# Folding the first group norm's scale into the weights in a kernel of two linear-attention blocks

## The diff under test

With s and b the scale and offset of the first norm in each channel, xn = s * x + b. The new kernel never forms `xn`:

- `x` itself is split into `x_hi` (ScalarE) and `x_lo` (GpSimd, one chunk on VectorE) as each chunk lands; the vectors are loaded from ScalarE's queue.
- The K and V weights are multiplied by s as they are rounded (ScalarE) and as the low part is taken (VectorE). In K the offset is the same at all positions, so the softmax drops it; in V it is a small product `cv`, added to the attention output.
- K's second half is done head half by head half; the transposes of exp(K) lie between pairs of V products. The products of `m` are reordered, and `m` has a bank for each quarter.
- `m` is scaled by s and gets the identity added on its diagonal quarters (`m_diag`), so that the y products contain `x`. The offset of y is m @ b, four small products with `m_raw`, added to the bias.
- The statistics of `y` are taken from PSUM, where the bias is not in yet; the bias enters the moments and the shift. ScalarE copies `y` out without the bias, and `out_base` gives it back at the end.
- The second block's weights are rounded after the transposed K is copied. The constant products are 10, 5 and 3 in place of 5, 6 and 6.

Declarations and renamed operands are left out where the lines are cut.

```diff
+        cv_ps = lambda h: psum[:, 7, h * D:(h + 1) * D]
+        attq_ps = lambda h: psum[:, 2 * h, 0:C]
+        m_ps = lambda oh, c: psum[:, 6 - 2 * oh + c, 0:P]
+        y_bias_ps = lambda oh: psum[:, 7, oh:oh + 1]
...
-        WARM_STATS, WARM_X, WARM_Y = 5, 6, 6
+        WARM_STATS, WARM_X, WARM_Y = 10, 5, 3
...
-            sp.dma_start(vecs[:, :, :], vectors).then_inc(vecs_loaded, 16)
...
+            def k0(h, j, c, w_part, x_part, start=False):
+                return pe.matmul(k0_bank(h, j), lhsT=w_part[:, c, tile(h)], rhs=x_part[:, c, chunk(j)],
+                                 start=start, stop=c == CH - 1 and w_part is w0_lo)
             def k0_first_half():
-                for j in range(NJ):
-                    pe.wait_ge(xn_hi_ready[j], 1)
+                pe.wait_ge(k_hi_ready, 1)
+                for j in range(NJ):
+                    pe.wait_ge(x_hi_ready[0][j], 1)
                     for h in range(CH):
-                        pe.matmul(k0_bank(h, j), lhsT=w0_hi[:, 0, tile(h)], rhs=xn_hi[:, 0, chunk(j)], start=True, stop=False)
-                    if j == 0:
-                        group_average(X, 1)
-                pe.wait_ge(w0_lo_ready, 1)
-                for j in range(NJ):
+                        k0(h, j, 0, w0_hi, x_hi, start=True)
+                group_average(X, 1)
+                for j in range(NJ):
+                    pe.wait_ge(x_lo_ready[0][j], 1)
                     for h in range(CH):
-                        pe.matmul(k0_bank(h, j), lhsT=w0_lo[:, 0, tile(h)], rhs=xn_hi[:, 0, chunk(j)], start=False, stop=False)
...
+                        k0(h, j, 0, w0_hi, x_lo)
+                pe.wait_ge(k_lo_ready, 1)
+                for j in range(NJ):
+                    for h in range(CH):
+                        k0(h, j, 0, w0_lo, x_hi)
...
+            def k0_second_half(h):
+                for j in range(NJ):
+                    pe.wait_ge(x_hi_ready[1][j], 1)
+                    k0(h, j, 1, w0_hi, x_hi)
+                for j in range(NJ):
+                    pe.wait_ge(x_lo_ready[1][j], 1)
+                    k0(h, j, 1, w0_hi, x_lo)
+                pe.wait_ge(k_lo_ready, 2)
+                for j in range(NJ):
+                    mm = k0(h, j, 1, w0_lo, x_hi)
+                mm.then_inc(k0_mm, 1)
...
+            def value_offset():
...
                 for h in range(CH):
...
+                        offset = gn_off[:, X, c:c + 1].broadcast_to([P, D])
+                        for b in range(HB):
+                            mm = pe.matmul(cv_ps(h)[head(b), :], lhsT=offset, rhs=w0[:, c, C + h * P + b * D:C + h * P + (b + 1) * D],
+                                           start=c == 0, stop=c == CH - 1, tile_position=(0, b * D), skip_group_check=True)
+                mm.then_inc(cv_mm, 1)
...
+            pe.wait_ge(k_hi_ready, 2)
+            k0_second_half(0)
+            k0_second_half(1)
+            value_offset()
+            pe.wait_ge(v_hi_ready, CH)
+            pe.wait_ge(v_lo_ready, CH)
+            v0_pair(0)
+            v0_pair(1)
...
-            for h in range(CH):
-                pe.wait_ge(k0_exp_ready, h + 1)
-                for t in range(NT):
-                    mm = pe.transpose(k0t_bank(h, t), k0_exp[:, h, tile(t)], ident[:, :])
-                    if t % TJ == TJ - 1:
-                        mm.then_inc(k0t_mm, 1)
...
+            transpose_k0(0)
+            v0_pair(2)
+            transpose_k0(1)
+            pe.wait_ge(cv_ready, 1)
+            v0_pair(3)
...
+                pe.wait_ge(attq_ready, h + 1)
...
+                    mm = pe.matmul(m_ps(oh, c), lhsT=attq[:, h, tile(c)], rhs=p0[:, h, tile(oh)], start=h == 0, stop=h == CH - 1)
+                    if h == CH - 1:
+                        mm.then_inc(m_mm, 1)
...
+            attention(0, range(NT - 2))
+            attention(1, range(NT - 2))
+            attention(0, range(NT - 2, NT)).then_inc(att_mm, 1)
+            attention(1, range(NT - 2, NT - 1))
+            pe.wait_ge(w0q_loaded, 16)
+            attention_query(0)
+            attention(1, range(NT - 1, NT)).then_inc(att_mm, 1)
+            pe.wait_ge(p0_loaded, 16)
+            m(0, 0)
+            attention_query(1)
+            m(0, 1)
+            for oh in range(CH):
+                m(1, oh)
...
+                    if first and j == 0:
+                        pe.wait_ge(m_hi_ready, 2 * h + (1 if c != h else 2))
+                    if last and j == 0:
+                        pe.wait_ge(m_lo_ready, 2 * h + (1 if c != h else 2))
...
-            attention(0, range(NT)).then_inc(att_mm, 1)
-            attention(1, range(NT)).then_inc(att_mm, 1)
-            pe.wait_ge(w0q_loaded, 16)
-            for h in range(CH):
-                attention_query(h)
-            pe.wait_ge(p0_loaded, 16)
-            pe.wait_ge(attq_ready, 1)
-            for oh in range(CH):
-                m(0, oh)
-                pe.wait_ge(attq_ready, 2)
-                m(1, oh).then_inc(m_mm, 1)
...
+            def y_offset():
+                pe.wait_ge(m_raw_ready, CH)
+                for oh in range(CH):
+                    for c in range(CH):
+                        mm = pe.matmul(y_bias_ps(oh), lhsT=m_raw[:, c, tile(oh)], rhs=gn_off[:, X, c:c + 1], start=c == 0, stop=c == CH - 1)
+                mm.then_inc(y_bias_mm, 1)
...
+            y_block(0, 0)
+            y_block(0, 1)
+            y_offset()
+            y_block(1, 0)
+            average_eps(Y, 0)
+            y(1, 1, m_hi, x_hi, True, False)
+            y(1, 1, m_hi, x_lo, False, False)
+            group_average(Y, 0)
+            y(1, 1, m_lo, x_hi, False, True).then_inc(y_mm, 1)
...
+                if s != X:
+                    dve.tensor_tensor(mean, mean, bias(s, c), ALU.add).then_inc(gn_stats[s][c], 1)
...
+                if s != X:
+                    dve.scalar_tensor_tensor(shift, neg, bias(s, c), col(V_GW + s, c), ALU.add, ALU.mult).then_inc(gn_shift_ready[s][c], 1)
...
             def x_low(c, j):
-                low_part(c, j, xn_lo, xn, xn_ready, xn_hi, xn_hi_ready, xn_lo_ready)
+                dve.wait_ge(x_hi_ready[c][j], 1)
+                dve.tensor_tensor(x_lo[:, c, chunk(j)], xs[:, c, chunk(j)], x_hi[:, c, chunk(j)].bitcast(F32), ALU.subtract).then_inc(x_lo_ready[c][j], 1)
+            def w0_low(c, cols, hi_ready, done):
+                dve.wait_ge(hi_ready, c + 1)
+                dve.scalar_tensor_tensor(w0_lo[:, c, cols], w0[:, c, cols], gn_scale[:, X, c:c + 1], w0_hi[:, c, cols].bitcast(F32),
+                                         ALU.mult, ALU.subtract).then_inc(done, 1)
...
@@ -549,70 +609,90 @@
             group_variance(X, 0)
             x_statistics(1, 1)
             affine(X, 0)
-            normalise(X, 0, 0, xn_hi, xs, xn_hi_ready)
             aggregate(X, 1)
             moments(X, 1)
-            normalise(X, 0, 0, xn, xs, xn_ready)
+            w0_low(0, k_cols, k_hi_ready, k_lo_ready)
             group_variance(X, 1)
-            x_low(0, 0)
+            x_low(1, 1)
             affine(X, 1)
-            normalise(X, 1, 0, xn_hi, xs, xn_hi_ready)
-            x_low(0, 1)
-            normalise(X, 1, 0, xn, xs, xn_ready)
-            for j in range(NJ):
-                x_low(1, j)
+            w0_low(1, k_cols, k_hi_ready, k_lo_ready)
+            for c in range(CH):
+                w0_low(c, v_cols, v_hi_ready, v_lo_ready)
...
+            dve.wait_ge(cv_mm, 1)
+            dve.tensor_copy(cv[:, :, :].rearrange("p h d -> p (h d)"), psum[:, 7, 0:CH * D]).then_inc(cv_ready, 1)
             for p in range(NT // 2):
...
+                dve.scalar_tensor_tensor(att[:, h, :], att_ps(h), k0_rsum[:, h:h + 1], cv[:, h, :], ALU.mult, ALU.add).then_inc(att_ready, 1)
...
+            def m_diagonal(oh):
+                dve.wait_ge(m_mm, CH * oh + oh + 1)
+                dve.scalar_tensor_tensor(m_diag[:, oh, :], m_ps(oh, oh), gn_scale[:, X, oh:oh + 1], ident[:, :], ALU.mult, ALU.add).then_inc(m_diag_ready, 1)
+            def m_low(oh):
+                c = 1 - oh
+                dve.wait_ge(m_hi_ready, 2 * oh + 1)
+                dve.scalar_tensor_tensor(m_lo[:, c, tile(oh)], m_ps(oh, c), gn_scale[:, X, c:c + 1], m_hi[:, c, tile(oh)].bitcast(F32),
+                                         ALU.mult, ALU.subtract).then_inc(m_lo_ready, 1)
+                dve.wait_ge(m_hi_ready, 2 * oh + 2)
+                dve.tensor_tensor(m_lo[:, oh, tile(oh)], m_diag[:, oh, :], m_hi[:, oh, tile(oh)].bitcast(F32), ALU.subtract).then_inc(m_lo_ready, 1)
...
-                dve.scalar_tensor_tensor(ys[:, h, chunk(j)], y_bank(h, j), col(V_B0, h), xs[:, h, chunk(j)], ALU.add, ALU.add).then_inc(y_ready, 1)
...
-                statistics(Y, h, j, ys[:, h, chunk(j)])
...
+                statistics(Y, h, j, y_bank(h, j))
...
+            for j in range(NJ):
+                y_statistics(0, j)
+            dve.wait_ge(y_bias_mm, 1)
```

(154 more changed lines are left out.)

97 lines of the change are left out of this document (36 added, 61 removed).

## What the kernel has to compute

```python
# block 1: 32 groups, 8 heads of 32 channels
xn  = group_norm(x, 32) * gn_w + gn_b
q, k, v = split(qkv_w @ xn)
k   = softmax(k, over the 1024 positions)
y   = x + proj_w @ concat_heads((k @ v.T).T @ q) + proj_b
# block 2: 8 groups, 8 heads
yn  = group_norm(y, 8) * gn1_w + gn1_b
q, k, v = split(w_qkv @ yn)
q   = softmax(q, over positions)
k   = softmax(k, over the 32 channels of a head)
o   = w_out @ concat_heads((k @ v.T).T @ q) + b_out
out = y + group_norm(o, 8) * gn2_w + gn2_b
```

## The kernel as it stood

| | us |
|---|---|
| time, median of 3 runs | 83.19 (83.18 to 83.64) |
| span of the profiled execution | 81.6 (cores: 78.6 to 81.6) |
| TensorE busy | 63.9 (78%) |
| VectorE busy | 53.7 (66%) |
| ScalarE busy | 28.1 (34%) |
| GpSimd busy | 23.6 (29%) |

### One profiled run, no edit

One profiled execution on the slowest core, in us unless ns is written; L12 is line 12 of the kernel. 1 busy time (PEld: TensorE's weight loads), 2 busy tenths in 40 slices (PEclk: granted clock), 3 DMA queues, 4 the chain that ended last, 5 costly groups with the idle time before them and its releaser, 6 DMA issues.

```text
span 81.6 us, 1526 instructions; the slowest of 8 cores (78.6 to 81.6 us)
## 1 busy us (share of the span) xinstructions
PE 63.9 (78%) x618; PEld 53.9 (66%) x618; DVE 53.7 (66%) x122; ACT 28.1 (34%) x49; POOL 23.6 (29%) x37
## 2 busy tenths in 40 slices
PE   0876959483599999999999999999999789981000
PEld 0866835341499999597888799799998365761000
DVE  0326497999594333434969966699899891697930
ACT  6000092950046008211005105129994803003820
POOL 6400238989200000000001602001976640003700
PEclk9999999999555799999999999999999999999555
DMA  0998996000000000000000000000000000000165
GB/s 23 259 175 152 334 330 269 4 0 0 0 0 8 0 0 0 8 4 0 0 0 0 0 8 0 0 0 0 0 0 8 0 0 8 0 0 0 70 259 185
DMA packets 2166, 4.29 MB, mean 53 GB/s; under 512 B 368, under 2 KB 368, under 8 KB 2160
## 3 DMA queue, kind: packets, MB, share of 16 engines
q1 hardware_dynamic: 2160, 4.20, 17.3%
HBM read 3.15 MB, written 1.05 MB: 52 GB/s over the span
## 4 chain that ended last, share of the span: by engine, by line
PE 53%; DVE 20%; DMA 8%; issue 6%; POOL 3%; ACT 3%; SPq 2%; DVEq 0%; POOLq 0%
PE psum L393 15%; PE psum L259 10%; DMA vecs<-vectors 8%; PE psum L343 6%; DVE xn_lo L533 4%; DVE gn_raw L489 3%; PE psum L299 3%; PE psum L369 3%; PE psum L324 2%; PE psum L382 2%; PE psum L306 2%; PE psum L290 2%; SPq L192 2%; PE psum L414 2%; POOL gn_rstd L807 2%
## 5 line engine op out<-in xcount | busy, mean ns | idle before, releaser
L807 POOL TENSOR_TENSOR gn_rstd<-gn_var,half_neg 128x1 f32<-128x1 f32 x6 | 3.8, 625 | 39.5 <-DVE gn_var L507 39.5
L393 PE MATMUL psum<-w_hi,yn_hi 128*128 128x256 f32 x32 | 9.3, 292 | 0.0
L393 PE MATMUL psum<-w_lo,yn_hi 128*128 128x256 f32 x32 | 9.0, 280 | 0.0
L393 PE MATMUL psum<-w_hi,yn_lo 128*128 128x256 f32 x32 | 9.0, 280 | 0.0
L222 PE MATMUL psum<-avg_x 128*128 128x128 f32 x34 | 6.9, 378 | 0.0
L222 PEld LDWEIGHTS psum<-avg_x 128*128 128x128 f32 x34 | 6.4, 283 | 0.1
L533 DVE TENSOR_TENSOR xn_lo<-xn,xn_hi 128x512 fp32r<-128x512 f32 x4 | 6.3, 1594 | 0.1
L393 PEld LDWEIGHTS psum<-w_hi,yn_hi 128*128 128x128 f32 x32 | 6.0, 188 | 0.2
L393 PEld LDWEIGHTS psum<-w_lo,yn_hi 128*128 128x128 f32 x32 | 6.0, 188 | 0.0
L393 PEld LDWEIGHTS psum<-w_hi,yn_lo 128*128 128x128 f32 x32 | 6.0, 188 | 0.0
L489 DVE BATCH_NORM_STATS2 gn_raw<-xs 128x6 f32<-128x512 f32 x4 | 2.8, 689 | 4.9 <-DMA xs<-x 4.9
(11 more groups left out here) (126 smaller groups left out, 165.3 us busy)
## 6 DMA issues: line engine op xcount, KB each, us to landing
xs<-x SPq DMA_DIRECT2D x4, 256.0 KB, 4.4
out<-result SPq DMA_DIRECT2D x4, 256.0 KB, 2.3
w<-w_qkv SPq DMA_DIRECT2D x1, 768.0 KB, 8.9
w<-w_kv SPq DMA_DIRECT2D x2, 256.0 KB, 7.2
w0q<-w_q SPq DMA_DIRECT2D x1, 256.0 KB, 7.5
p<-w_proj SPq DMA_DIRECT2D x1, 256.0 KB, 7.9
wo<-w_out SPq DMA_DIRECT2D x1, 256.0 KB, 8.1
vecs<-vectors SPq DMA_DIRECT2D x1, 8.0 KB, 6.5
```

Source lines behind the costliest of these rows:

```text
L393: mm = pe.matmul(kv_bank(g, t), lhsT=y_part[:, c, tile(t)], rhs=w_part[:, c, g * KV:(g + 1) * KV], start=c == 0 and t % 2 == 0 and y_part ...
L807: pool.tensor_tensor(gn_rstd[:, s, c:c + 1], gn_var[:, s, c:c + 1], half_neg[:, :], ALU.pow).then_inc(gn_rstd_ready[s][c], 1)
```

## Timing with the edit

Change in run time: -1.2%.

| | before | after |
|---|---|---|
| time, median of 20 runs | 83.42 us (82.99 to 84.42) | 82.74 us (81.63 to 84.03) |
| ratio to before | | 0.988, 95% interval 0.985 to 0.991 |
| span of the profiled execution | 81.6 us | 81.5 us (cores: 78.6 to 81.5) |
| TensorE, VectorE, ScalarE busy | 63.9, 53.7, 28.1 us | 65.9, 47.1, 31.9 us |

The change made the kernel 1.2% faster, where 8% was forecast.

The account below looks back on a forecast made before the run. The prediction took TensorE's wait for VectorE until V starts as the bound. Its terms, -5.4 for V's start, -2.3 for V's products and +0.7 behind V, sum to -7.0, so 83.19 becomes 76.2 us, range 74.6 to 78.6.

Parts of the forecast that it names:

- The small products and their outputs behind V: From V's end to y: the path had 6.3 us, transposes only move, and the additions cost 0.7 us in the sum.
- the wait that bounded the kernel: Ahead of V, TensorE waits for VectorE; removing this moves V's start from 22.64 to about 17.2 us, 5.4 us gained.
- The constant products: Ahead of K: ten in place of five take 5.0 us from 3.2 on, 2.48 us for five.
- its 24 products: In K, 24 products of 512 columns cost 0.235 us each at full clock, so 5.6 us.
- step 2: In V, 48 products at full clock cost 0.117 us each, so 5.6 us, 2.3 less than 7.88.
- GpSimd as a risk: Milder loss, no size given: its low parts delay rstd, or its later splitting of block 2's weights slows VectorE.
- the diagonal: Between V's end and y, adding the identity to m costs about 0.4 us.
- The offset product: Between V's end and y, it adds 0.1 to 0.3 us.
- Statistics from PSUM: Between y and block 2, they gain little, since most of the 7.57 us is TensorE's own 24 products.
- block 2 stays: Block 2 is bound by TensorE, so its time does not change.
- The strongest way to slower: Half clock through K and V after a denser start adds 11.2 us, giving 87.4 us; slower at all had chance 0.03.

## Afterwards

### Why the prediction was wrong

The forecast was 76.2 us, 7.0 us under before. The kernel came out at 82.74 us against 83.42, ratio 0.988 (0.985 to 0.991). The direction was right and the size was not.

**The main cause.** The small products and their outputs behind V, which the change reorders and adds to, give back 3.5 us where 0.7 was forecast. The change does remove the wait that bounded the kernel: on the three cores whose K ran at full pace V starts at 18.1 to 18.6 us, where on the three cores that never lost their clock before it started at 21.6 to 22.2. But from the first attention product to the first y product the kernel took 4.4 us before and 6.9 after, and from y to block 2 it took 7.8 and now 8.8. On the slowest core of each profile the sum is: V's start -1.6, V with the transposes -2.1, attention to y +2.5, y to block 2 +1.0, together -0.2 us, as block 2's start shows (44.36 and 44.15 us). In a second profile of the changed kernel, with fewer cores at a low clock, V's start is -3.6 and the other three are as good as unchanged, together -2.15 us (42.21 for 44.36). So the +3.5 behind V is in both, and V's start, forecast at -5.4, is the other miss. Experiments show what 2.1 of the +2.5 is. With TensorE's already fulfilled waits left out it fell by 0.8 us, and the kernel took 80.64 us, 0.969 of before (0.963 to 0.974). With the old order of query and output products it fell by 1.3 us, and the kernel took 80.67 us, 0.967 (0.957 to 0.976). In a kernel with both of these and the two edits told below it was 4.8 us. That kernel, which also has the scale freed from GpSimd and TensorE's idle gap filled, took 78.52 us, 0.942 of before (0.938 to 0.947), where the changed kernel on the same chip took 82.04. The last 0.4 us is TensorE's idle time for VectorE's attention output, since both halves' attention sums now close at the very end; this is read from the trace, no run took it out.

Step by step:

1. *Removing the wait on the last low part lets V start at 17.2 us.* The mechanism was right, the size was not: 18.1 to 18.6 us at full pace, 19.3 by the median of the profile after, 20.8 on the slowest core. The forecast had K start at 10.9 us and V 6.3 behind it. K started at 11.0 to 11.6 at full pace, which is near by luck, since two wrong terms nearly cancel. The constant products were priced at 2.48 us for five, as they took in the first microseconds; behind ten others the five took 1.36 us, and TensorE was free at 9.1 and not 10.9. What came last was the scale, on seven of eight cores. GpSimd's subtraction of a low part of x (9.73 to 10.99 us) held VectorE's one-column product to 1.14 us instead of 0.15. From K to V it was 7.0 us at full pace and not 6.3: K spanned 6.6 us with the averaging, where its 24 products alone were priced at 5.6, and TensorE idled 0.36 us in it for the second half's scaled weights, which came at 14.7 and not at 14; then came the small offset products (0.39). On the slowest core the half clock of step 2 added 2.1 us. The prediction named GpSimd as a risk, but by way of rstd, not of the scale. With that subtraction moved to VectorE, K and V started 0.9 us earlier by the median core and the kernel took 80.39 us, 0.969 of before (0.957 to 0.981).

   This is told by the Trainium skill, "SBUF — State Buffer", section "Who interferes with whom": a VectorE instruction with two SBUF inputs contends with a GpSimd instruction that reads SBUF, and the port pair that they share is an exclusive lock, where the order of issue decides who waits. The trace agrees: the scale has two SBUF inputs, started 0.14 us after GpSimd's subtraction and ended 0.02 us after it.

2. *V's 48 products fall from 7.9 to 5.6 us, 2.3 us gained by the clock.* The price was near (5.9 us after), but it was read from the one core that the page shows. On four of the eight cores V had taken 5.75 us before, and nothing was to be had there. And the fall of the clock was not removed but moved. TensorE stood idle for 2.6 us ahead of K, and on four of eight cores the granted clock then was at its lower level (1.2 of 2.4 GHz) in K; a fifth ran K's first half at that pace under a record of full clock. The slowest core's K spanned 8.8 us where it was 6.7 at full clock. With the gap filled by seven more constant products no core lost its clock in K, and the kernel took 81.17 us, 0.975 (0.969 to 0.982), where the unfilled kernel, run again on another chip, was at 0.981 (0.975 to 0.986). The slowest cores gain, but the two intervals overlap, so the size is open.

   The Trainium skill, "TensorE: Matmul & The Clock Gate", section "What's actually happening", says that half rate is the default and activity releases it; the trace agrees, in that a clock fallen behind idle time came back during the products that followed, by 18 us on the slowest core.

3. *Behind V the diagonal adds 0.4 us and nothing else changes.* This step failed, and most of the error behind V is here: +2.5 us from attention to y for 0.4. The diagonal costs nothing on the path: with the old order of the query and output products and the diagonal in place it is 1.8 us from the first output product to y, as before. With both other causes taken away attention to y is indeed 0.4 us longer than before, but the agreement is luck: these 0.4 us lie ahead of the output products, in the wait for VectorE's attention output. The reordered products had been read as neutral. VectorE's four short outputs now stand in a row with TensorE's products between them, and the first output half is complete only after 12 of the 16 passes, so that the 1.8 us from output products to y became 3.1. The diff showed this order. It also showed two waits for each of the 16 tiles, where there had been one for every four; the prediction gave waits no price, and they cost 0.8 us (120 attention products took 2.14 us, and 1.25 without the repeated waits).

4. *The offset product costs 0.1 to 0.3 us.* It takes 0.79 us on TensorE's path: four products with one column each, but each is two passes, and each pass loads a full block of weights; TensorE's weight loads are busy through the whole stretch. No run without it was made; the chain of waits shows it in every kernel with the change.

5. *Statistics from PSUM gain little, block 2 stays.* Both held: block 2 to the end was 37.2 us before and 37.3 after, and y to block 2 grew by 1.0 us, of which the offset product is 0.8.

The strongest way to slower, half clock through all of K and V, came about in part: through most of K, on half of the cores.

### What to carry to other kernels

When a change takes away the wait that bounds a stage, follow the path all the way to the next full stretch of work: short products joined by short outputs can lose by their order and by repeated waits alone, here 2.1 us of what was won. Read clock losses on every core before counting them as gain, and try to keep TensorE busy up to the first real product. Keep GpSimd's long subtractions away from VectorE's one-column steps that others wait for.

### What the runs showed of the hardware

- A wait of TensorE on a value that is long reached isn't free: 24 of them less made attention 0.8 us shorter, about 0.03 us each, and 120 products took 1.25 us in place of 2.14.
- With the gap ahead of K filled (TensorE idle for 0.2 to 0.7 us) no core lost its clock; with 0.7 to 3.8 us of idle time four of eight did in one execution and two of eight in another, and not always those with the longest.
- A VectorE product of one column took 1.14 us beside a GpSimd subtraction and 0.14 us without it.
- Eight passes with one moving column and a full block of weights took 0.79 us, about 0.1 us each, where passes of 512 columns took 0.235.
- Constant products at a granted clock of 1.00 in the record took 0.25 us a pass in the first microseconds and 0.14 us behind ten others. On one core of the changed kernel ten passes of constants still took 2.48 us at 8.4 us, and the first four K products behind them 2.08 at a recorded clock of full, where others took 1.36 and 1.20. The record alone didn't tell the pace, and the runs don't show why.
